# Rotated rows of an interaction layer ordered by field, and loaded by one transfer in place of three

**Trace summary.** How to read it: one execution, slowest core, us unless ns; L and a number is a source line. 1 busy time by engine, 2 the same in 40 slices (tenths; PEclk the granted TensorE clock), 3 DMA queues, 4 the chain that set the end, 5 groups by cost and what they waited for, 6 DMA issues and landing times. The chain is left out here.

```text
span 2544.8 us, 35455 instructions
## 1 busy us (share of the span) xinstructions
PE 2387.3 (94%) x8296; PEld 1531.2 (60%) x8296; DVE 2219.8 (87%) x2071; ACT 1405.5 (55%) x1571; POOL 2138.9 (84%) x1332
## 2 busy tenths in 40 slices
PE   0699999999999999999999999999999999999999
PEld 0366666656666666666666666666666566666655
DVE  0599998999999999999999989999998999999971
ACT  1265565655555565555656555565655555565554
POOL 6589989889998999899998889889988898976660
PEclk9899999999999999999999999999999999999999
DMA  2787778877777877787788778777878877877730
GB/s 64 192 198 199 203 185 188 199 184 196 196 199 179 203 200 187 189 199 203 189 196 198 186 181 202 198 189 199 197 186 181 193 189 188 195 199 192 192 109 0
DMA packets 168370, 466.08 MB, mean 183 GB/s; under 512 B 55160, under 2 KB 69624, under 8 KB 160637
## 3 DMA queue, kind: packets, MB, share of 16 engines
q1 hardware_dynamic: 133670, 348.37, 51.4%
q10 hardware_dynamic: 14632, 111.63, 20.3%
q0 software_dynamic: 19968, 5.15, 2.4%
HBM read 455.13 MB, written 9.84 MB: 183 GB/s over the span
## 5 line engine op out<-in xcount | busy, mean ns | idle before, releaser
L333 POOL TENSOR_TENSOR lo<-prod,hi 128x1024 fp32r<-128x1024 f32 x576 | 1380.8, 2399 | 198.4 <-ACT hi L698 163.9
L598 DVE TENSOR_TENSOR prod<-x0rep,maps 128x1024 f32<-128x1024 f32 x896 | 1065.1, 1215 | 46.6 <-DMA x0rep<-x0rows 41.0
L801 PE MATMUL ps_z<-prod,w_sb 128*128 128x512 f32 (+1 forms) x2176 | 1013.3, 595 | 13.4 <-DVE prod L578 13.4
L698 ACT ACTIVATE hi<-prod 128x1024 fp32r<-128x1024 f32 x576 | 610.0, 1059 | 564.9 <-DVE prod L598 527.4
L843 PE MATMUL ps_z<-hi,w_lo 128*128 128x512 f32 x1792 | 764.2, 426 | 4.8 <-ACT hi L698 3.4
L817 PE MATMUL ps_z<-lo,w_hi 128*128 128x512 f32 x1792 | 700.2, 472 | 71.1 <-POOL lo L333 66.2
L843 PE MATMUL ps_z<-hi,w_hi 128*128 128x512 f32 x1792 | 708.2, 395 | 0.0
L469 POOL DMA_INDIRECT emb<-tbl,ids_sb x624 | 601.1, 963 | 125.6 <-issue 93.7
L801 PEld LDWEIGHTS ps_z<-prod,w_sb 128*128 128x128 f32 (+1 forms) x2176 | 413.3, 190 | 366.1 <-issue 313.8
L698 ACT ACTIVATE hi<-ps_v 128x1024 fp32r<-128x1024 f32 x384 | 394.3, 1027 | 305.3 <-DVE ps_v L598 282.8
L817 PEld LDWEIGHTS ps_z<-lo,w_hi 128*128 128x128 f32 x1792 | 329.9, 189 | 298.0 <-issue 122.8
(11 more groups left out here) (60 smaller groups left out, 629.2 us busy)
## 6 DMA issues: line engine op xcount, KB each, us to landing
x0rep<-x0rows SPq DMA_DIRECT2D x640, 256.0 KB, 4.1
x0rep<-x0rows SPq DMA_DIRECT2D x1280, 128.0 KB, 4.4
x0rot<-x0rows ACTq DMA_DIRECT2D x186, 546.0 KB
emb<-tbl,ids_sb POOLq DMA_INDIRECT x624
x0rows<-x0stack ACTq DMA_DIRECT2D x62, 78.0 KB
x0rows<-x0stack ACTq DMA_DIRECT2D x62, 42.0 KB
x0rep<-w_split SPq DMA_DIRECT2D x1, 1920.0 KB, 8.2
logits<-logit SPq DMA_DIRECT2D x15, 128.0 KB, 6.7
```

The costliest lines, as they stand in the source:

```text
L333: op(low, product, high.bitcast(F32), ALU.subtract).then_inc(done, 1)
L598: nc.vector.tensor_tensor(out, pair(parity, j), twice(maps), ALU.mult) \
L698: nc.scalar.activation(hi[:, split_slot(q, c, k, HIS), :, :], product_of(q, c, k), ACT.Copy).then_inc(s_hi, 1)
L801: last = nc.tensor.matmul(z[:, :], w[0:rows, tile, :], x[0:rows, i, :], start=first and i == 0, stop=final and i == len(tiles) - 1)
```

**Starting point.**

| what | value |
| --- | --- |
| median of 3 runs | 2556.0 us (2544.34 to 2557.56) |
| the profiled execution, its span | 2546.58 us, 2544.8 us |
| VectorE (DVE) busy | 2219.8 us (87%) |
| GpSimd (POOL) busy | 2138.9 us (84%) |
| ScalarE (ACT) busy | 1405.5 us (55%) |
| queue of SyncE (q1): packets, MB, share of 16 DMA engines | 133670, 348.37, 51.4% |
| queue of ScalarE (q10): packets, MB, share of 16 DMA engines | 14632, 111.63, 20.3% |

**Task.**

```python
e = stack([tbl_f[ids[:, f]] for f in range(39)], axis=1)      # 2048 x 39 x 16
x0 = xk = e
for idx, (W, b) in enumerate(params):                         # three layers, 128 maps each
    z = relu(einsum('bhd,bkd,hks->bsd', x0, xk, W) + b[None, :, None])
    if idx != n_layers - 1:
        xk = z[:, :half, :]
        direct.append(z[:, half:, :])
    else:
        direct.append(z)
z = sum(concatenate(direct, axis=1), axis=-1)
h = concatenate([z, dense_ctx], axis=1)                       # then 272 -> 512 -> 256 -> 1
```

**Patch.** The three copies of the fields are interleaved: partition 3h + i holds field h for rotation group i, where it was 39i + h. ScalarE writes each copy to every third column of emb_rot. The store into x0rows reads every third partition of x0stack. The load of x0rot becomes one transfer over 117 partitions with a source pattern of three levels (fields, groups, consecutive rows), and the waits count one transfer. On the host the rows of the weights of layer 0 are put in the same order.

```diff
             for at_row, rows in ((0, F), (F, ROWS - F)):
-                eng.dma_start(x0rows[parity, at_row:at_row + rows, :], x0stack[0:rows, :]).then_inc(s_store, 16)
+                eng.dma_start(x0rows[parity, at_row:at_row + rows, :], x0stack[0:ROT * rows:ROT, :]) \
+                    .then_inc(s_store, 16)
...
             for first, tiles, landed in groups:
-                for i in range(ROT):
-                    rows = x0rows[parity, T0 * i + first:T0 * i + first + 1, :]
-                    rows = bass.AP(rows.tensor, rows.offset, [[CHUNK, F], [1, tiles * CHUNK]])
-                    eng.dma_start(x0rot[F * i:F * (i + 1), first:first + tiles, :].rearrange("p a n -> p (a n)"),
-                                  rows).then_inc(landed, 16)
+                rows = x0rows[parity, first:first + 1, :]
+                rows = bass.AP(rows.tensor, rows.offset, [[CHUNK, F], [T0 * CHUNK, ROT], [1, tiles * CHUNK]])
+                eng.dma_start(x0rot[0:ROWS0, first:first + tiles, :].rearrange("p a n -> p (a n)"),
+                              rows).then_inc(landed, 16)
...
                 if start and j == 0:
-                    dve.wait_ge(s_rot_start, 16 * ROT)
+                    dve.wait_ge(s_rot_start, 16)
                 if j == (1 if start else 0):
-                    dve.wait_ge(s_rot, 16 * ROT * (n + 1))
+                    dve.wait_ge(s_rot, 16 * (n + 1))
...
                 for i in range(ROT):
-                    nc.scalar.activation(emb_rot[:, :, F * i:F * (i + 1)].rearrange("p d f -> p f d"),
+                    nc.scalar.activation(emb_rot[:, :, i:ROWS0:ROT].rearrange("p d f -> p f d"),
                                          emb[:, :, :], ACT.Copy).then_inc(s_spread, 1)
...
-        w0a[i * F + h, t] = w0[h, k]
+        w0a[ROT * h + i, t] = w0[h, k]
         if r:
-            w0b[i * F + h, t] = w0[k, h]
+            w0b[ROT * h + i, t] = w0[k, h]
```

**Outcome.** Run time went down by 2.4%.

The changed kernel took 2486.15 us (median of four runs, 2482.53 to 2489.7) against 2551.78 us for the kernel before in the same comparison. The ratio is 0.9755 with a 95% interval of 0.9718 to 0.9793: 2.4% faster. The profiled execution has a span of 2488.0 us, 56.8 us shorter than before.

What follows compares the result with a forecast made beforehand. The prediction took TensorE to bound the kernel and subtracted 0.8 us at the start and about 5 us of low-part waits: 2556 - 0.8 - 5 = 2550 us, between 2528 and 2575.

Steps and rivals of the forecast that it cites:

- hardly a gap: TensorE, busy 2387.3 us, was said to work about 37 us per chunk of 512 columns almost without idle time.
- The place where x0rot is wanted and waited for: Load issued at 1022.61, used by VectorE at 1037.28 after waiting 1.75 us; 95.7 us of waits in 58 chunks.
- Bytes, the size of a piece and all arithmetic stay: Load of x0rot: three transfers of 546 KB become one, with the same 117 pieces of 14 KB per chunk.
- about 0.77 us less issue time in each chunk: ScalarE's queue: three issues of x0rot take 1.15 us; some 0.77 us go, so the load may land that much earlier.
- slack: VectorE's wait for x0rot, 1.65 us a chunk: most was said not to delay TensorE, several product buffers behind.
- 5 us of the 66.2 us: TensorE's waits for GpSimd's low parts, which follow VectorE by way of ScalarE: about 5 us was counted as saved.
- strongest way to a loss: Fewer DMA engines or crowded replicated rows: x0rot 5 us later, TensorE losing about 1 us a chunk, 2620 us; slower overall 0.17.

**Why the prediction was wrong.**

The prediction was 2550 us, between 2528 and 2575, most likely within 0.5% of the time before. Measured were 2486.15 us against 2551.78 us, a ratio of 0.9755.

The main cause of the gain: the load of the rotated rows (x0rot) takes little more than half the time on the DMA engines, because its pieces of 14 KB, while in flight, go to partitions spread from 0 to 116 instead of 39 neighbours. A piece took 1081 ns on average before and 584 ns after, by the packet records of the traces. The share of its queue fell from 20.3% to 11.6% of the DMA engines' time for the same 111.6 MB, which is 133 and 74 us of engine time for each of 62 loads, the stores of the rows included. With the load cut into three transfers again, which read just as the kernel before does but still spread over the destination, the kernel was as fast (ratio 0.9738, share 13.0%, 661 ns for a piece). With three transfers to 39 neighbouring partitions each, and the store, the copies and the order in x0rot as in the changed kernel, the gain was gone (ratio 0.9988, share 20.1%, 1079 ns).

How many engines work on the load did not change, by a count of packets. In the kernel before, the queue has 14632 packets for 62 chunks, 236 each: 117 pieces of x0rot, 60 stored rows, and 59 of 4 bytes. The changed kernel has 210, with 33 of 4 bytes, 26 fewer for two transfers fewer. That fits one packet of 4 bytes per engine and transfer, with 13 engines for each transfer of 39 rows, seven for the store of 21, and 13 again for the one of 117 (a count; the profile names no engines). The Trainium skill, "DMA: Bandwidth & Descriptors", section "Why a DMA increments its semaphore by 16 and not by 1", says that the largest number up to 16 which divides the outermost size of both sides is taken; the trace agrees, with those 26 packets.

If each of 13 engines takes consecutive rows, they work at one time on partitions 0, 3, 6 ... 36 in the first transfer of the kernel before, and on 0, 9, 18 ... 108 in the changed kernel. The runs show that this spread decides; what in the memory it relieves, they do not show. The Trainium skill, "SBUF — State Buffer", section "Door 1: The DMA port swizzle", says that the rate of transfers depends on how many of 16 ports the partitions reach. By its map, as an estimate, those two sets reach 8 and 13 ports. The trace agrees in direction, with 133 us of engine time in a chunk before and 74 us after; that the ports are the reason was not tried.

Point by point:

- That TensorE bounds the kernel was right as far as its busy share goes (94% before, 95% after), but "hardly a gap" was too much: the gain came out of the gaps in which its weight loads waited for GpSimd's low parts, 122.0 us in all. (A product is split into a high part, which ScalarE rounds, and a low part, the rest, which GpSimd or VectorE makes.) The place where x0rot is wanted and waited for was right.
- "Bytes, the size of a piece and all arithmetic stay" was right, but the step from it was the first that failed. The prediction took the load to be as long as before and counted only about 0.77 us less issue time in each chunk. The issue of the load shrank by 1.15 - 0.84 = 0.31 us, and that of the two stores, which now read every third partition, grew from 0.66 to 1.55 us, a term that the prediction did not have. So no issue time was saved at all. What counted was the 133 - 74 = 59 us of engine time in a chunk: from its first packet to its last the load took 10.9 us before and 5.7 us after.
- The second step that failed: VectorE waited about 1.65 us in each chunk for x0rot, and the prediction called most of that slack, since VectorE runs ahead of TensorE by several products. The wait for x0rot beyond the first one fell from 95.7 us to 11.2 us, and the span by 56.8 us, about two thirds of it. (Of the 95.7 us, 14.1 us still belonged to the start; it was 1.46 us in each later chunk, and is now nothing.) VectorE runs ahead for products that are used whole. But a delayed product also delays ScalarE's high part and GpSimd's low part, and GpSimd is busy 84% of the span; that this leaves it too little room to catch up is how we read the waits. TensorE's weight loads for low parts waited 122.0 us for GpSimd before and 67.5 us after, 54.5 us less, about as much as the span lost. The match is not exact in every run: with three spread transfers they waited 91.9 us at the same gain. The prediction named this chain, and credited it with 5 us of the 66.2 us that TensorE's matmuls showed as waits for low parts.
- That a wait for x0rot reaches the end of the kernel was shown from the other side: with the same fast transfer issued four items later (an item is one product tile of a chunk's list), VectorE waited 151.1 us for it beyond the first wait, and the ratio to the kernel before was 0.998. The price is not one to one: that kernel waits longer for x0rot than the kernel before (151.1 to 95.7 us) and is as fast. The kernel before also waited 41.0 us for the replicated rows (which another queue loads for layers 1 and 2), the late one 14.7 us, and the changed kernel 19.1 us; whether that makes up the difference was not tried.
- The prediction's strongest way to a loss, a load on fewer DMA engines that lands 5 us later, did not come: the packets fit 13 engines before and after. That the load and the replicated rows get in each other's way is real, though. In the kernel before, with x0rot issued two items earlier, VectorE waited 255.2 us for the replicated rows, and the kernel was 5.55% slower.

**What to carry to other kernels.**

When a change alters which partitions a transfer fills, read the share of its queue in the DMA engines' time against its bytes before taking "the same bytes in the same pieces" as the same cost. What counted here is where the pieces that are in flight together go, not the number of transfers. And before a wait of a feeding engine is called slack, follow its products through every engine behind it: the busiest of them may have no room to catch up.

**What the hardware showed that was not expected.**

The same 117 pieces of 14 KB per chunk took 133 us of DMA engine time, stores included, with 39 neighbouring partitions per transfer, and 74 to 84 us with partitions spread over 117, whether in one transfer or in three. The issue of a transfer took about twice as long when its pattern had a stride over partitions or a level more: three loads took 1.15 us in the kernel before, 2.34 us to every third partition, and 2.50 us to neighbouring partitions from a source of three levels. And with the long load issued only two items earlier the kernel was 5.55% slower, with 255.2 us of waits for the transfers of another queue, where there were 41.0 us.
